# Graph attention finish with division and bias in one VectorE operation per tile and head, and the time-feature biases moved to the second layer's mixing stage

## The chip, the cores and the metric

One core of a Trainium2 chip runs the kernel. The metric is the device time of one execution, in microseconds (us). Engines are named as in the profile: PE is TensorE, DVE is VectorE, ACT is ScalarE, POOL is GpSimd, SP is SyncE.

## The reference

A two-layer graph transformer over 3125 nodes of 256 features and 53125 edges. Each layer adds a graph part and a mixing part to the nodes and then a mixture of experts. Only the parts that the change touches, cut down:

```
# layer 0, graph attention (4 heads of 64)
w   = e / maximum(rowsum, 1e-12)[src]
out = stack([segment_sum(w[:, hd:hd+1] * x[dst], src) for hd in range(4)])
out = elu(out + b)                       # b: L0_gnn_b, 64 values, the same for each head
x   = x + out + mix(xn);  x = x + experts(layernorm(x))

# layer 1, graph adapter
time_feat = relu(edge_attr @ W_time.T + b_time)          # b_time: L1_gnn_b_time
sums      = segment_sum(time_feat, src);  counts = segment_sum(1, src)
node_time_feat = sums / maximum(counts, 1.0)[:, None]
fused = relu(concat([node_feat, node_time_feat]) @ W_fusion.T + b_fusion)
```

## The kernel before

The nodes stay in SBUF as 25 tiles of 125 (`x`, P = 125, T = 25). The program is a row of stages; each is a block of instruction streams, one per engine, with semaphores between them. The class `Stage` closes a block; where a stage owns semaphores, `__exit__` clears them and puts a barrier over all engines.

In order: the first stage (sorting of edges, tables, the mixing part of layer 0); edge aggregation (`edge_aggregation`), in which SP loads slots, POOL gathers table rows, PE forms sums and DVE adds them into `agg`; the finish of the graph attention (`gat_finish`); routing and experts of layer 0 (`moe`); the mixing stage of layer 1 (`l1_keys_values`); its update stage (`l1_update`); routing and experts of layer 1. `edge_aggregation` and `gat_finish` lie within an outer stage "G", which owns the buffer `agg` and no semaphore.

`agg` has 325 columns for each tile: 4 x 64 sums of the heads, 4 of the weights (the denominators), 64 of the time features and 1 of the counts. Aggregation does not add `b_time` to the time features: DVE takes max(product, -b_time) at L863 in place of relu(product + b_time), and the missing count x b_time is added afterwards, for each node.

`gat_finish` does that and the rest, in five chunks of five tiles:
- DVE inverts the denominators (L996, L998), multiplies the heads by them (L1003, one instruction of 1280 columns for each chunk), then for each chunk adds max(o, 0) to x (L1010) and min(exp(o), 1) to x (L1013), and takes the statistics of the chunk before (L1019, one for each tile).
- POOL adds the bias `b` to each divided chunk (L1035), then forms count x b_time (L1038) and adds it to the time sums in `g["time"]` (L1041).
- ACT copies the counts (L1047), takes 1 from x (L1050), and forms exp(o) of each chunk once POOL has added the bias (L1054).
- SP fetches the two biases (L991, L992).

In edge aggregation SP's stream begins with a bias (L781), four copies of the time weights (L784) and the loads of slots (L788), on which POOL's gathers (L808) wait.

The mixing stage of layer 1 goes tile by tile. SP fetches three weight matrices (L1725 to L1727), then the node rows that the experts of layer 0 left in memory (L1732), then weights for later, at the end those of the update stage (L1690). POOL sets two constants and then only passes on that a tile has arrived. DVE centres the key and value weights (L1785 to L1789), and for each tile takes statistics (L1761, L1766), normalises (L1779), sums squares (L1808), inverts (L1774, L1813) and scales keys and values (L1817); PE transposes (L1838), projects (L1846) and multiplies keys by values (L1855). The update stage reads `g["time"]` (L1947, L1957), while its POOL adds biases (L1991); behind it come two exits at once, of the update stage and of the one around it.

## Time and profile before

| what | us |
|---|---|
| median of 3 runs | 2471.17 |
| the three runs | 2468.76, 2471.17, 2474.5 |
| the profiled execution | 2474.35 |
| its span, first to last instruction | 2472.6 |
| finish of the graph attention, on DVE | 1180.56 to 1229.59 |
| mixing stage of layer 1 | 1724.56 to 1876.00 |

The profile is of one execution. Its span starts at 0 with the first instruction, and all times of rows are counted from there. A row of a timeline gives the start, the length, the engine and line, the operation with output and inputs, the count when equal instructions are merged (the length then goes from the first start to the last end), and in brackets how long the engine stood idle before it and what ended that.

### The profile page before, as it was taken

To read this page: it belongs to the slowest core of one execution; us is meant where nothing else is said; L and a number is where in the kernel's file an instruction comes from. 1 tells how busy PE (TensorE), PEld (TensorE's weight loads), DVE (VectorE), ACT (ScalarE), POOL (GpSimd) and SP (SyncE) were. 2 spreads that over 40 slices of the span, in tenths; PEclk is the share of its full clock that TensorE was granted. 3 is DMA by queue.
4 is the path that set the end of the run, shared out by engine and by line. 5 is a ranking of instruction groups with operands and counts; after the bars stand their busy time and mean duration, and the time that the engine had idled before them with its cause. 6 is when DMAs were issued, how large, how long until landed. Compare 5 with 4: busy or idle time off the path is not lost. (4 is left out here: it accounts for less than half of the span.)

```text
span 2472.6 us, 39185 instructions
## 1 busy us (share of the span) xinstructions
PE 1945.0 (79%) x11341; PEld 1588.5 (64%) x11342; DVE 1260.3 (51%) x2633; ACT 583.7 (24%) x1907; POOL 1276.5 (52%) x1150
## 2 busy tenths in 40 slices
PE   0477678830988888888059999996798949999997
PEld 0354357720666666666058999996455749999997
DVE  8511121101788888887953333332774565555553
ACT  0020023300222222222223333332343311111111
POOL 2777777775777777776413444442001124444443
PEclk9985579965999999998559999998898759999999
DMA  7910000001222222224071222221700332222221
GB/s 216 135 24 13 14 14 14 14 14 56 51 59 50 58 50 59 50 58 29 20 240 34 32 38 33 37 34 45 245 0 0 113 91 34 33 33 33 32 33 17
DMA packets 176458, 133.26 MB, mean 54 GB/s; under 512 B 89418, under 2 KB 157719, under 8 KB 176280
## 3 DMA queue, kind: packets, MB, share of 16 engines
q0 software_dynamic: 48896, 50.22, 12.3%
q1 hardware_dynamic: 117952, 81.55, 12.1%
q10 hardware_dynamic: 9558, 0.90, 0.3%
q8 instruction: 21, 0.34, 0.1%
q14 instruction: 31, 0.24, 0.0%
HBM read 91.19 MB, written 43.26 MB: 54 GB/s over the span
## 5 line engine op out<-in xcount | busy, mean ns | idle before, releaser
L459 POOL DMA_INDIRECT slots<-A_pay,A_row_i x416 | 412.6, 992 | 177.4 <-issue 130.6
L808 POOL DMA_INDIRECT D_hg<-table,D_pay x440 | 420.0, 955 | 139.8 <-issue 132.8
L904 PE MATMUL bank<-D_val,D_hot 128*125 128x325 f32 x880 | 284.7, 447 | 3.9 <-issue 2.9
L1590 PEld LDWEIGHTS bank<-E_xT,E_w 128*128 128x128 f32 x2240 | 261.5, 194 | 2.8
L1590 PE MATMUL bank<-E_xT,E_w 128*128 128x128 f32 x2240 | 261.8, 277 | 0.0
L1411 POOL DMA_INDIRECT out_dram<-E_y,M_place x56 | 133.1, 2377 | 224.9 <-DVE E_sel L1424 202.5
L858 DVE TENSOR_TENSOR G_agg<-G_agg,bank 125x325 f32 x440 | 215.5, 490 | 39.4 <-DVE G_agg L858 23.7
L1411 POOL DMA_INDIRECT sums<-E_y,M_place x56 | 119.2, 2129 | 222.9 <-DVE E_y L1509 116.9
L1470 PEld LDWEIGHTS bank<-E_xT,E_w 128*128 128x128 f32 x1792 | 210.1, 193 | 2.8
L1470 PE MATMUL bank<-E_xT,E_w 128*128 128x128 f32 x1792 | 210.3, 276 | 0.0
L1483 PE MATMUL bank<-M_w_out,E_hT 128*128 x896 | 202.8, 379 | 1.2 <-DVE E_y L1509 1.2
L904 PEld LDWEIGHTS bank<-D_val,D_hot 128*125 128x125 f32 x880 | 155.3, 191 | 59.3 <-DVE G_agg L858 14.4
L1528 ACT ACTIVATE E_hT<-bank,M_b 128x128 f32<-128x128 f32 x448 | 121.9, 383 | 265.6 <-PE bank L1470 265.6
L1483 PEld LDWEIGHTS bank<-M_w_out,E_hT 128*128 128x128 f32 x896 | 165.9, 190 | 21.8 <-issue 1.6
L1604 PE MATMUL bank<-M_w_out,E_hT 128*128 x672 | 154.4, 379 | 0.7 <-DVE E_y L1637 0.7
L1400 POOL DMA_INDIRECT E_xt<-xn_rows,M_token x112 | 115.1, 1028 | 55.5 <-issue 31.7
L1604 PEld LDWEIGHTS bank<-M_w_out,E_hT 128*128 128x128 f32 x672 | 123.3, 190 | 15.6 <-issue 1.1
L848 DVE TENSOR_TENSOR D_val<-D_hg,bank 128x1024 f32<-128x1024 f32 x110 | 133.1, 1210 | 0.0
L923 PEld LDWEIGHTS bank<-el,D_hotT 125*128 125x128 f32 x880 | 110.1, 196 | 34.1 <-issue 34.1
L915 PE MATMUL bank<-ident,D_hot 128*125 128x128 f32 x440 | 75.3, 294 | 65.2 <-DVE D_hot L842 65.0
L1507 DVE TENSOR_TENSOR E_y<-bank,M_b 128x256 f32<-128x256 f32 x56 | 23.8, 425 | 201.0 <-PE bank L1483 201.0
L915 PEld LDWEIGHTS bank<-ident,D_hot 128*125 128x125 f32 x440 | 57.6, 191 | 105.9 <-issue 105.6
(345 smaller groups left out, 3111.0 us busy)
## 6 DMA issues: line engine op xcount, KB each, us to landing
W_w_in<-in_L_ffn_w_T SPq DMA_DIRECT2D x32, 341.0 KB
W_w_in<-in_L_ffn_W_T SPq DMA_DIRECT2D x16, 512.0 KB
M_w_out<-in_L_ffn_W_T SPq DMA_DIRECT2D x8, 1024.0 KB
slots<-A_fill SPq DMA_DIRECT2D x8, 935.0 KB, 10.2
D_pay<-slots SPq DMA_DIRECT2D x110, 68.0 KB, 1.9
D_hg<-table,D_pay POOLq DMA_INDIRECT x440, 2.4
slots<-A_pay,A_row_i POOLq DMA_INDIRECT x416
A_pay<-in_edge_attr SPq DMA_DIRECT2D x16, 400.0 KB, 7.7
```

The costliest lines, as they stand in the source:

```text
L459: gp.indirect_dma_start(g["slots"], bass.IndirectOffsetOnAxis(ap=row_i[0:lanes, c:c + 1], axis=0), pay[0:lanes, c, :], None).then_inc(s_sc ...
L808: gp.indirect_dma_start(hg[:, b, j, :], None, g["table"], bass.IndirectOffsetOnAxis(ap=pay[:, b, j, AT + 1:PAY].bitcast(I32), axis=0)).the ...
L848: v.tensor_tensor(val[:, p, :, 0:O_W].rearrange("p j (h f) -> p j h f", h=NH), hg[:, b, :, 0:HD].unsqueeze(2).broadcast_to([128, G, NH, HD ...
L858: v.tensor_tensor(tile_of(agg, window[j]), tile_of(agg, window[j]), bank[4 + j][0:P, 0:VW], ALU.add).then_inc(s_agg, 1)
L904: pe.matmul(bank[4 + j][0:P, 0:VW], hot[:, b % VR, j, :], val[:, b % VR, j, :], start=True, stop=True).then_inc(s_main, 1)
L915: mm = pe.transpose(bank[0][0:P, j * 128:(j + 1) * 128], hot[:, b % VR, j, :], g["ident"][:, :])
L1411: gp.indirect_dma_start(target["rows"], bass.IndirectOffsetOnAxis(ap=place[:, t:t + 1], axis=0), y[:, t % 2, :], None, bounds_check=N - 1, ...
L1470: mm = pe.matmul(hb[b][m // 4][:, m % 4 * 128:(m % 4 + 1) * 128], w1[:, b, c, m * 128:(m + 1) * 128], xT[:, b, c, :], start=c == 0, stop=c ...
L1483: mm = pe.matmul(yb[:, 0:D], hT[:, b, n, :], w_out["t"][:, bass.ds(e, 1), n, :].rearrange("p o f -> p (o f)"), start=n == 0, stop=n == HC - 1)
L1528: o = act.activation(hT[:, b, n, :], hb[b][n // 4][:, n % 4 * 128:(n % 4 + 1) * 128], ACT.Relu, bias=tile_of(w_out["b1"], e)[:, n:n + 1])
L1590: pe.matmul(out, w13[:, b, c, part, m * 128:(m + 1) * 128], xT[:, b, c, :], start=c == 0, stop=c == 1)
L1604: mm = pe.matmul(yb[:, 0:D], hT[:, b, n, :], w_out["t"][:, bass.ds(e, 1), n, :].rearrange("p o f -> p (o f)"), start=n == 0, stop=n == HC - 1)
```

## The change

The outer stage gets a buffer and a semaphore for the bias `b`, which SP fetches at the start of edge aggregation. In `gat_finish` the five divisions become 100 operations, one for each tile and head, of 64 columns: sum x inverse denominator + bias. POOL's additions of the bias go; the exponentials wait for the divisions. The time sums and counts are copied to `g["time"]` in one ACT copy, without b_time; the two POOL instructions that add count x b_time go to the mixing stage of layer 1, behind POOL's loop over the tiles, with their own transfer of b_time.

```diff
@@ build
                 g["agg"] = agg.sb("agg", [P, T, VW])
+                g["gat_bias"], g["s_gat_bias"] = agg.sb("gat_bias", [P, HD]), agg.sem("gat_bias")
@@ edge_aggregation, sync
             sp.dma_start(bt[:, :], a["L1_gnn_b_time"].unsqueeze(0).broadcast_to([128, HD])).then_inc(s_bt, 16)
+            sp.dma_start(g["gat_bias"][:, :], a["L0_gnn_b"].unsqueeze(0).broadcast_to([P, HD])).then_inc(g["s_gat_bias"], 16)
             sp.wait_ge(s_zero, 1)
@@ gat_finish
-        @block.sync
-        def _(sp):
-            sp.dma_start(bias[:, :], a["L0_gnn_b"].unsqueeze(0).broadcast_to([P, HD])).then_inc(s_b, 16)
-            sp.dma_start(bt[:, :], a["L1_gnn_b_time"].unsqueeze(0).broadcast_to([P, HD])).then_inc(s_bt, 16)
...
             v.wait_ge(s_den, 2)
+            v.wait_ge(g["s_gat_bias"], 16)
 
             def divide(c):
-                t = slice(c * CH, (c + 1) * CH)
-                v.tensor_tensor(heads(t), heads(t), den[:, t, :].unsqueeze(3).broadcast_to([P, CH, NH, HD]),
-                                ALU.mult).then_inc(s_o, 1)
+                for t in range(c * CH, (c + 1) * CH):
+                    for h in range(NH):
+                        cols = slice(h * HD, (h + 1) * HD)
+                        o = v.scalar_tensor_tensor(out=agg[:, t, cols], in0=agg[:, t, cols], scalar=den[:, t, h:h + 1],
+                                                   in1=bias[:, :], op0=ALU.mult, op1=ALU.add)
+                o.then_inc(s_o, 1)
@@ gat_finish, gpsimd
             gp.memset(one_less[:, :], -1.0).then_inc(s_const, 1)
-            gp.wait_ge(s_b, 16)
-            for c in range(T // CH):
-                t = slice(c * CH, (c + 1) * CH)
-                gp.wait_ge(s_o, c + 1)
-                gp.tensor_tensor(heads(t), heads(t), bias[:, :].unsqueeze(1).unsqueeze(1).broadcast_to([P, CH, NH, HD]),
-                                 ALU.add).then_inc(s_ob, 1)
-            gp.wait_ge(s_bt, 16)
-            gp.tensor_tensor(extra[:, :, :], bt[:, :].unsqueeze(1).broadcast_to([P, T, HD]),
-                             agg[:, :, O_C:VW].broadcast_to([P, T, HD]), ALU.mult).then_inc(s_extra, 1)
-            gp.wait_ge(s_extra, 1)
-            gp.tensor_tensor(g["time"][:, :, 0:HD], agg[:, :, O_T:O_C], extra[:, :, :], ALU.add)
@@ gat_finish, scalar
-            act.copy(g["time"][:, :, HD:HD + 1], agg[:, :, O_C:VW])
+            act.copy(g["time"][:, :, :], agg[:, :, O_T:VW])
...
-                act.wait_ge(s_ob, c + 1)
+                act.wait_ge(s_o, c + 1)
@@ l1_keys_values, sync
             sp.dma_start(wo[:, :, :], a["L1_mix_w_out_T"].rearrange("(k p) f -> p k f", p=128)).then_inc(s_w, 16)
+            sp.dma_start(bt[:, :], a["L1_gnn_b_time"].unsqueeze(0).broadcast_to([P, HD])).then_inc(s_bt, 16)
@@ l1_keys_values, gpsimd
             over_rounds(gp, step, T // R - 1, R, T % R + R)
+            gp.wait_ge(s_bt, 16)
+            gp.tensor_tensor(extra[:, :, :], bt[:, :].unsqueeze(1).broadcast_to([P, T, HD]),
+                             g["time"][:, :, HD:HD + 1].broadcast_to([P, T, HD]), ALU.mult).then_inc(s_extra, 1)
+            gp.wait_ge(s_extra, 1)
+            gp.tensor_tensor(g["time"][:, :, 0:HD], g["time"][:, :, 0:HD], extra[:, :, :], ALU.add)
```

The order of instructions at three places. First DVE in the finish (`F_den` holds the inverse denominators, `G_agg` is `agg`), before:

```order
L994 UNCONDITIONAL_BRANCH
L996 TENSOR_SCALAR F_den<-G_agg 125x100
L998 RECIPROCAL F_den<-F_den 125x100
L1003 TENSOR_TENSOR G_agg<-G_agg,F_den 125x5x256 x5
L1010 SCALAR_TENSOR_TENSOR x_nodes<-G_agg,x_nodes 125x1280
L1013 SCALAR_TENSOR_TENSOR x_nodes<-F_low,x_nodes 125x1280
L1010 SCALAR_TENSOR_TENSOR x_nodes<-G_agg,x_nodes 125x1280
L1013 SCALAR_TENSOR_TENSOR x_nodes<-F_low,x_nodes 125x1280
```

and with the change, whose lines are numbered 5 to 9 lower there:

```order
L985 UNCONDITIONAL_BRANCH
L987 TENSOR_SCALAR F_den<-G_agg 125x100
L989 RECIPROCAL F_den<-F_den 125x100
L997 SCALAR_TENSOR_TENSOR G_agg<-G_agg,F_den,G_gat_bias 125x64 x100
L1005 SCALAR_TENSOR_TENSOR x_nodes<-G_agg,x_nodes 125x1280
L1008 SCALAR_TENSOR_TENSOR x_nodes<-F_low,x_nodes 125x1280
L1005 SCALAR_TENSOR_TENSOR x_nodes<-G_agg,x_nodes 125x1280
L1008 SCALAR_TENSOR_TENSOR x_nodes<-F_low,x_nodes 125x1280
```

Five instructions over 1280 columns have become 100 over 64; what follows is the same.

Then POOL from the end of aggregation to routing (the rows ISA belong to the exits of stages), before:

```order
L117 ISA
L1028 UNCONDITIONAL_BRANCH
L1030 MEMSET F_one_less 125x1
L1035 TENSOR_TENSOR G_agg<-G_agg,F_bias 125x5x256 x5
L1038 TENSOR_TENSOR F_extra<-F_bt,G_agg 125x1600
L1041 TENSOR_TENSOR time<-G_agg,F_extra 125x25x64
L114 UNCONDITIONAL_BRANCH
L117 ISA
L1180 UNCONDITIONAL_BRANCH
L1184 IOTA R_lane_one 125x1
L1186 IOTA R_pair_no 125x50
L1192 TENSOR_TENSOR R_coded<-R_at_tile,R_pair_no 125x10x56 x5
```

and with the change:

```order
L117 ISA
L1023 UNCONDITIONAL_BRANCH
L1025 MEMSET F_one_less 125x1
L114 UNCONDITIONAL_BRANCH
L117 ISA x2
L1164 UNCONDITIONAL_BRANCH
L1168 IOTA R_lane_one 125x1
L1170 IOTA R_pair_no 125x50
L1176 TENSOR_TENSOR R_coded<-R_at_tile,R_pair_no 125x10x56 x5
```

The seven TENSOR_TENSOR of the finish are gone, and the exit behind it has two ISA rows for one.

Last, SP at the start of edge aggregation and POOL in the mixing stage of layer 1, with the change (`K_time_bias` is b_time):

```order
L114 UNCONDITIONAL_BRANCH
L780 UNCONDITIONAL_BRANCH
L782 DMA D_bt<-in_L_gnn_b_time 128x64
L783 DMA G_gat_bias<-in_L_gnn_b 125x64
L786 DMA D_wt<-in_L_gnn_W_time_T 32x64 x4
L790 DMA D_pay<-slots 128x136 x8
L1052 DMA W_w_in<-in_L_ffn_W_T 128x1024 x4
```

```order
L1733 MEMSET K_dots 128x512
L1734 MEMSET K_eps 125x1
L96 UNCONDITIONAL_BRANCH
L96 ISA
L96 REGISTER_ALU
L96 COMPARE_AND_BRANCH
L1741 TENSOR_TENSOR K_extra<-K_time_bias,time 125x1600
L1744 TENSOR_TENSOR time<-time,K_extra 125x25x64
L114 UNCONDITIONAL_BRANCH
L117 ISA
L1972 UNCONDITIONAL_BRANCH
```

On SP the row `G_gat_bias` is new, ahead of the time weights and the loads of slots. On POOL the two TENSOR_TENSOR rows are new, behind the loop over the tiles (the L96 rows).

## Rows read from the trace of the kernel before

**Rows 1.** Part 2 of the page: busy tenths in 40 slices.
```profile
PE   0477678830988888888059999996798949999997
...
DVE  8511121101788888887953333332774565555553
```

**Rows 2.** Busy times by stretch: us, PE, PEld, DVE, ACT, POOL, then PEclk, DMA share, GB/s.
```profile
1180.50:1229.70 49.20, 0.00 (x0) 0.00 (x0) 48.79 (x42) 12.88 (x11) 27.07 (x8) 0.50 0.01 1
1724.00:1876.00 152.00, 125.87 (x474) 71.81 (x474) 100.31 (x236) 51.73 (x130) 0.56 (x2) 0.89 0.36 111
```

**Rows 3.** Timeline of DVE in the finish: start, us, engine, line, operation [idle before <- releaser].
```profile
1181.67 14.58 DVE L1003 TENSOR_TENSOR G_agg<-G_agg,F_den 125x1280 f32<-125x1280 f32 x5
1196.17 3.91 DVE L1010 SCALAR_TENSOR_TENSOR x_nodes<-G_agg,x_nodes 125x1280 f32<-125x1280 f32 x1
...
1208.15 4.48 DVE L1013 SCALAR_TENSOR_TENSOR x_nodes<-F_low,x_nodes 125x1280 f32<-125x1280 f32 x1
...
1214.20 1.47 DVE L1010 SCALAR_TENSOR_TENSOR x_nodes<-G_agg,x_nodes 125x1280 f32<-125x1280 f32 x1
...
1217.11 1.73 DVE L1019 BATCH_NORM_STATS2 stats<-x_nodes 125x6 f32<-125x256 f32 x5
...
1226.23 3.36 DVE L1019 BATCH_NORM_STATS2 stats<-x_nodes 125x6 f32<-125x256 f32 x10
1230.42 0.20 DVE L145 TENSOR_TENSOR mv<-stats 125x25 f32<-125x25 f32 x1 [0.83 <-PEq L118]
```

**Rows 4.** The divisions as a line (min/median/max ns), then POOL and ACT in the finish.
```profile
L1003 DVE TENSOR_TENSOR G_agg<-G_agg,F_den x5: 1486/3910/4009, 1181.7 to 1192.3; 125x1280 f32<-125x1280 f32 x5
...
1202.61 4.16 POOL L1038 TENSOR_TENSOR F_extra<-F_bt,G_agg 125x1600 f32<-125x1600 f32 x1
1202.68 1.27 ACT L1054 ACTIVATE F_low<-G_agg 125x1280 f32<-125x1280 f32 x1 [2.64 <-POOL G_agg L1035]
...
1206.85 4.44 POOL L1041 TENSOR_TENSOR time<-G_agg,F_extra 125x1600 f32<-125x1600 f32 x1
```

**Rows 5.** First stage, DVE: timeline of 25 small operations, then their line (min/median/max ns).
```profile
43.27 4.62 DVE L208 SCALAR_TENSOR_TENSOR A_cum<-A_cum,A_tot,A_onehot 128x50 f32<-128x50 f32 x25
...
L208 DVE SCALAR_TENSOR_TENSOR A_cum<-A_cum,A_tot,A_onehot x50: 264/432/599, 43.3 to 63.4; 128x50 f32<-128x50 f32 x25, 128x366 f32<-128x366 f32 x25
```

**Rows 6.** Timeline of DVE in the first layer's routing: ten small operations.
```profile
1232.11 3.32 DVE L1204 TENSOR_SCALAR R_xn<-x_nodes,mv,rstd 125x256 f32<-125x256 f32 x10 [0.27 <-ACT rstd L1375]
```

**Rows 7.** Timeline of DVE behind the double exit of the second layer.
```profile
1952.42 0.20 DVE L145 TENSOR_TENSOR mv<-stats 125x25 f32<-125x25 f32 x1 [1.10 <-PEq L118]
```

**Rows 8.** Start of edge aggregation on SP; then its gathers, by line, on POOL.
```profile
603.45 0.35 SPq L781 DMA_DIRECT2D D_bt<-in_L_gnn_b_time  x1
603.89 2.70 SPq L784 DMA_DIRECT2D D_wt<-in_L_gnn_W_time_T  x4
...
L808 POOL DMA_INDIRECT D_hg<-table,D_pay x440 | 420.0, 955 | 139.8 <-issue 132.8 <-DVE D_val L848 7.0
```

**Rows 9.** Timeline of the mixing stage: DVE's start; later SP, DVE and PE.
```profile
1732.80 2.29 DVE L1785 TENSOR_REDUCE K_mean<-K_wkv 128x32 f32<-128x2048 f32 x1 [19.53 <-DMA K_wo<-in_L_mix_w_out_T]
...
1780.43 0.40 SPq L1690 DMA_DIRECT2D L_wd<-in_L_gnn_W_down_T  x1
...
1784.50 0.40 DVE L1779 TENSOR_SCALAR K_xn<-x_nodes,mv,rstd 125x256 f32 x1
...
1785.97 1.22 DVE L1808 TENSOR_REDUCE K_var<-K_sq 125x16 f32<-125x1024 f32 x1 [0.39 <-ACT K_sq L1901]
...
1787.93 1.29 DVE L1817 TENSOR_TENSOR K_kvn<-bank,K_var 125x512 f32<-125x512 f32 x2
...
1790.09 1.88 PE L1846 MATMUL bank<-K_wkv,K_xT 128*125 128x512 f32 x4
```

**Rows 10.** Timeline of the update stage's start: POOL beside DVE.
```profile
1878.60 1.62 POOL L1991 TENSOR_TENSOR U_xb<-U_xn,L_bo 125x256 f32<-125x256 f32 x2 [0.46 <-DVE U_tm L1957]
...
1879.47 0.90 DVE L1955 TENSOR_SCALAR U_xn<-x_nodes,mv,rstd 125x256 f32<-125x256 f32 x1
```

More of the change, by code:

```diff
@@ L976, in gat_finish @@
         den = st.sb("den", [P, T, NH])
-        bias = st.sb("bias", [P, HD])
+        bias = g["gat_bias"]
         low = st.sb("low", [P, T, NH * HD])
         one_less = st.sb("one_less", [P, 1])
-        bt = st.sb("bt", [P, HD])
-        extra = st.sb("extra", [P, T, HD])
-        s_b, s_bt, s_den, s_o, s_ob, s_exp, s_less, s_x, s_const, s_extra = (st.sem(n) for n in (
-            "bias", "time_bias", "den", "o", "o_bias", "exp", "x_less_1", "x", "const", "extra"))
+        s_den, s_o, s_exp, s_less, s_x, s_const = (st.sem(n) for n in ("den", "o", "exp", "x_less_1", "x", "const"))
         block = st.block()
-        def heads(t):
-            return agg[:, t, 0:O_W].rearrange("p t (h f) -> p t h f", h=NH)
-        @block.sync
-        def _(sp):
-            sp.dma_start(bias[:, :], a["L0_gnn_b"].unsqueeze(0).broadcast_to([P, HD])).then_inc(s_b, 16)
-            sp.dma_start(bt[:, :], a["L1_gnn_b_time"].unsqueeze(0).broadcast_to([P, HD])).then_inc(s_bt, 16)
         @block.vector
@@ L1714, in l1_keys_values @@
         gm = st.sb("gm", [128, KV // 128, D])
+        bt = st.sb("time_bias", [P, HD])
+        extra = st.sb("extra", [P, T, HD])
+        s_bt, s_extra = st.sem("time_bias"), st.sem("extra")
         s_y = st.sems("y", R)
```

## The prediction

> **What bounds the kernel now.** I read the page first. Its busy shares and the forty slices [rows 1] show a program in stages: TensorE leads almost everywhere. It shows 0 in three slices, and in the last of these, near 1200 us, DVE shows 9. The chain of waits on the page reaches back only to the last expert stage, so it says nothing of this place; I asked for stretches instead. The change touches three. Edge aggregation (603 to 1180.5) has its own limit, read off below. In the finish of the graph attention (1180.5 to 1229.7) [rows 2] PE does nothing, DVE is busy 48.79 of 49.20 us, POOL 27.07, ACT 12.88: every microsecond taken from DVE's sequence there comes off the total. In the mixing stage of the second layer (1724 to 1876) PE is busy 125.87 of 152.00 us and POOL 0.56.
>
> The timeline of the finish [rows 3] then shows how DVE spends it. Five divisions take from 1181.67 to 1196.17, 14.50 us. The adds and statistics take from 1196.17 to the end of the last, 1226.23 + 3.36 = 1229.59, which is 33.42 us. The reader is to see that the same instruction has two prices: L1010 takes 3.91 us while POOL works, and 1.47 us from 1214.20 on, when POOL's last instruction (1206.85 + 4.44 = 1211.29) is over [rows 3, 4]. ACT's last instruction had ended at 1202.68 + 1.27 = 1203.95 already, and L1013 at 1208.15 still took 4.48, so POOL is the cause and not ACT. The fastest division took 1.49 us, the median one 3.91 [rows 4]: the two engines take turns there, and of such a 3.9 us about 1.4 is DVE's own.
>
> **Divisions, with the bias in them: +5.1 us.** 5 instructions of 1280 columns become 100 of 64 columns, each with a scalar read from a column. The trace holds the same operation in the same form: 25 of 50 columns run from 43.27 for 4.62 us, the shortest 0.264 long, so one starts every (4.62 - 0.264) / 24 = 0.182 us; the longest, of 366 columns, is 0.599 long [rows 5]. The slope is 0.335 / 316 = 1.06 ns a column, so 64 columns cost 0.182 + 14 x 0.00106 = 0.196 us, and a hundred 19.6 us. Against 14.50 that is +5.1. Lower bound: TENSOR_SCALAR of 256 columns, 10 in 3.32 us with the last 0.41 long, start every 0.323 us; less 192 columns that is 0.124, so 12.4 us in all [rows 6]. Upper bound: no overlap at all, 0.264 + 0.015 = 0.279 each, 27.9 us. I take 0.196, since it is the same operation, operand kinds and nearly the same width.
>
> That row says that small pieces are dear: of the 0.196 us only 64 x 0.00106 = 0.068 is columns. The Trainium skill has a rule that speaks against this edit: VectorE: DVE Perf Modes, section The TRN2 errata, says that a fixed latency is paid per instruction and advises tiles of at least 512 elements. The row agrees, with about 0.13 us fixed. Another page, Vector Engine (DVE) Microarchitecture Reference, section Measured stream behaviour on trn2, puts the fixed part at about 75 ns; by that one operation would be an estimated 0.142 us, a hundred 14.2 us, and the total 5.4 us lower than by the row. The row decides the sum.
>
> **Adds and statistics: -10.6 us.** POOL no longer computes in this stage, so each of the five pairs should cost what the undisturbed ones do: 1214.20 to 1217.11, 2.91 us. A group of five statistics costs 3.36 (ten) - 1.73 (five) = 1.63 [rows 3]. From 1214.20 to 1229.59, 15.39 us, lie three pairs and four groups; with the other two pairs and the first group that is 15.39 + 5.82 + 1.63 = 22.84 us against 33.42. Bounds: nothing gained (if something else slowed them) to 10.6. I take all of it, since three of the five pairs already show the price.
>
> **ACT's longer copy and the moved waits: 0.** The copy of the time sums grows from 25 to 1625 columns; L1054 does 1280 in 1.27 us [rows 4], so it takes about 1.6. The five x - 1 behind it (6.4 us) then end near 1188.7 and the exponentials follow the divisions, the last near 1202.6, while the add that needs it comes after 1218. This hides under DVE's sequence; without that cover it would cost at most 1.6. The bias, fetched in aggregation now, is there hundreds of microseconds early.
>
> **Stage exit: +0.3 us.** The outer stage now owns a semaphore, so its exit adds a clear and a barrier (one more ISA row on POOL). At a single exit DVE stands 0.83 us ahead of L145 [rows 3]; at a double one, in the second layer, 1.10 [rows 7]. The difference is 0.3; bounds 0 and 1.10.
>
> **One more transfer on SP ahead of aggregation: +0.4 us.** SP issues L781, the four of L784, then the first load of slots, on which POOL's first gather waits. The 440 gathers keep POOL busy 420.0 us and stand 132.8 in issue and only 7.0 behind DVE [rows 8]: POOL paces this stage, so a later first load shifts it all. The new issue stands between L781 and L784, which start 0.44 apart. I take 0.4; bounds 0 (if the 2.70 us of L784 holds a stall that absorbs it) and 0.44. On SP in the finish two issues go, worth nothing: DVE does not wait for them.
>
> **The two POOL instructions in the mixing stage: +0.7 us.** They can start when the last rows have arrived. SP waits for the same event with L1690, at 1780.43 [rows 9]. In the finish they were recorded as 4.16 and 4.44 us [rows 4], each with a DVE step of 1.4 inside; alone about 2.8 and 3.1. So they hold POOL from 1780.5 to 1783.3 and from 1783.4 to 1786.5. Who is behind? In the update stage TENSOR_SCALAR L1955 takes 0.90 us beside POOL's two additions of 1878.60 to 1880.22, where L1779, of the same shape, takes 0.40 undisturbed [rows 9, 10]: it waits for POOL's instruction to end. Here that is L1779 at 1784.50: held to about 1786.5, 2.0 us late. DVE has 0.39 idle before L1808, so the products' input L1817 comes 1.7 late; it ended at 1789.2 and PE's next L1846 starts at 1790.09, 0.9 of slack. PE's instructions stand end to end there, so what is left, 0.7, is not won back. Bounds: 0 (no overlap with L1779) and, if every DVE instruction stands while POOL computes, 8.6 - 0.4 - 0.9 = 7.3. The extra issue on SP, 0.4, delays loads of rows; DVE's first instruction, at 1732.80, waits for wo, which is issued ahead of it, so it costs nothing [rows 9].
>
> For this term the rows show the one-input instruction held, and none of a reduction or a PSUM operand beside POOL. The Trainium skill, SBUF — State Buffer, section Who interferes with whom, says that the pair of ports which DVE shares with GpSimd is locked for a whole instruction, and that reductions never ask for it; by that the small price holds.
>
> **Sum.** 5.1 - 10.6 + 0.3 + 0.4 + 0.7 = -4.1 us. The profiled execution took 2474.35 (span 2472.6), so it would become 2470.2. It lies 3.2 above the median of the three runs shown, 2471.17; from that median I forecast **2467.1 us**, 0.17% less. A measurement of this kernel tells about 0.2%, 4.9 us, from no change, so this counts as within it.
>
> **Rivals.**
> - *Cheap small operations.* They overlap like TENSOR_SCALAR: 12.4 us for the hundred, so -2.1 - 10.6 + 1.4 = -11.3, 2459.9. For it: [rows 6]. Against: [rows 5], the same operation. Chance 0.08. By the page's 75 ns it would be an estimated -9.5, 2461.7.
> - *Dear small operations: slower.* Each holds DVE for its whole duration of 0.279 us: 27.9 us, so +13.4 - 10.6 + 1.4 = +4.2, 2475.4. It decides from 0.237 us apiece, where 100 of them eat the 10.6 less 1.4. Against: [rows 5], where the next one starts well before the one ahead ends; for it only that a row of agg is 325 words long, an odd step, which those instructions lack. Chance 0.04.
> - *The collision moves along.* POOL's 8.6 us in the mixing stage stop all of DVE: 7.3 for 0.7, so +2.5, 2473.7. For it: TENSOR_TENSOR and SCALAR_TENSOR_TENSOR wait too [rows 3]. Against: the large DVE instructions of that loop read PSUM or reduce. Chance 0.05.
> - *The tail does not shrink,* since something other than POOL slowed it: +6.5, 2477.7. Against: the 4.48 us with ACT idle. Chance 0.03.
>
> **How the numbers follow.** The forecast case keeps 0.80. Its terms give -5.2 (mixing stage free, 0.19 apiece) to -2.5 (mixing stage 2), and the measurement adds some 1.5 either way: 2464.5 to 2470.2. About a third of it, 0.24, lies beyond -4.9. Faster by over 0.2%: 0.24 + 0.08 = 0.32. Slower by over 0.2%: the tail's 0.03, 0.02 of the dear ones, 0.01 of the collision, 0.06. Within: 0.62. The range takes in the whole forecast case, the upper half of the cheap rival below it, and ends above at no change: 2461.5 to 2471.0. Left out are some 0.04 of the cheap rival, the 0.12 of the other three and a few hundredths of the measurement.
>
> **What would show it.** Right: a hundred instructions in 19.6 us, no DVE add above 1.5 us, the finish at about 44.4 us instead of 49.9 (1180.5 to 1230.4), the first gather 0.4 later, one L1779 of about 2.4 us. Wrong: a division phase under 15 or over 24 us; adds of 4 us with POOL idle; L1808 or L1817 stretched in the mixing stage; a PE gap of several microseconds there; or a DVE gap marked issue among the hundred.

## The result

The kernel before took 2470.56 us (median of 20 runs), the changed one 2466.59 us (20 runs): ratio 0.9985, 95% interval 0.9978 to 0.9991, so 4.0 us less, between 2.2 and 5.4. A second series of the changed kernel gave 2467.74 against 2472.57, ratio 0.9981 (0.9972 to 0.9990). The forecast was 4.1 us less, 2467.1, with 2461.5 to 2471.0 as its range; the difference is under the 0.2% that counts as told apart, which was its likeliest case (0.62).

### The profile page after: what moved, and what is told of

Same layout as the page of the kernel before. It is cut to its first block and busy times, and to the rows that moved or that the text cites. A ratio compares the mean times of both kernels' runs of the same rounds, so it can differ in the third digit from the quotient of the medians.

```text
span 2462.9 us, 39287 instructions
## 1 busy us (share of the span) xinstructions
PE 1934.9 (79%) x11341; PEld 1581.0 (64%) x11342; DVE 1255.8 (51%) x2728; ACT 584.0 (24%) x1907; POOL 1253.8 (51%) x1145
```

## The profile after

Busy times by stretch of the changed kernel, the finish and the mixing stage of the second layer, in the columns of [rows 2]:

```profile
1175.72:1220.37 44.65, 0.00 (x0) 0.00 (x0) 43.35 (x137) 14.08 (x11) 0.10 (x1) 0.50 0.00 0
...
1715.57:1868.56 152.99, 126.66 (x474) 72.16 (x474) 100.56 (x236) 51.80 (x130) 6.78 (x4) 0.89 0.37 111
```

POOL went from 27.07 us of the finish to 0.10, and from 0.56 us of the mixing stage to 6.78. DVE still has no gap worth the name in the finish. Its timeline there, against [rows 3]:

```profile
1175.78 0.26 DVE L987 TENSOR_SCALAR F_den<-G_agg 125x100 f32<-125x100 f32 x1 [0.95 <-PEq L118]
1176.07 0.78 DVE L989 RECIPROCAL F_den<-F_den 125x100 f32<-125x100 f32 x1
1176.88 19.68 DVE L997 SCALAR_TENSOR_TENSOR G_agg<-G_agg,F_den,G_gat_bias 125x64 f32<-125x64 f32 x100
1196.48 1.49 DVE L1005 SCALAR_TENSOR_TENSOR x_nodes<-G_agg,x_nodes 125x1280 f32<-125x1280 f32 x1
1198.00 1.49 DVE L1008 SCALAR_TENSOR_TENSOR x_nodes<-F_low,x_nodes 125x1280 f32<-125x1280 f32 x1
...
1216.02 3.36 DVE L1014 BATCH_NORM_STATS2 stats<-x_nodes 125x6 f32<-125x256 f32 x10
1220.42 0.20 DVE L145 TENSOR_TENSOR mv<-stats 125x25 f32<-125x25 f32 x1 [1.04 <-PEq L118]
```

The hundred take 19.60 us from 1176.88 to the first add (14.50 before). From there to the end of the last statistics, 1216.02 + 3.36 = 1219.38, it is 22.90 us (33.42 before), and every add takes 1.47 to 1.49. ScalarE's timeline shows its longer copy, which ends long before the hundred do, and the last exponential:

```profile
1175.85 1.57 ACT L1031 COPY time<-G_agg 125x1625 f32<-125x1625 f32 x1 [6.68 <-POOL F_one_less L1025]
1177.32 6.37 ACT L1034 ACTIVATE x_nodes<-x_nodes,F_one_less 125x1280 f32<-125x1280 f32 x5
...
1196.60 1.27 ACT L1038 ACTIVATE F_low<-G_agg 125x1280 f32<-125x1280 f32 x1 [2.65 <-DVE G_agg L997]
```

That one ends at 1197.87, and the fifth pair of adds needs it at 1214.61. The start of edge aggregation on SP, against [rows 8], then the two POOL instructions that moved, with the one-input DVE instruction beside them:

```profile
602.12 0.35 SPq L782 DMA_DIRECT2D D_bt<-in_L_gnn_b_time  x1
602.51 0.33 SPq L783 DMA_DIRECT2D G_gat_bias<-in_L_gnn_b  x1
602.89 1.71 SPq L786 DMA_DIRECT2D D_wt<-in_L_gnn_W_time_T  x4
```
```profile
1773.62 2.91 POOL L1741 TENSOR_TENSOR K_extra<-K_time_bias,time 125x1600 f32<-125x1600 f32 x1 [57.48 <-DMA x_nodes<-sums]
1776.61 3.31 POOL L1744 TENSOR_TENSOR time<-time,K_extra 125x1600 f32<-125x1600 f32 x1
```
```profile
1774.81 1.29 DVE L1810 TENSOR_TENSOR K_kvn<-bank,K_var 125x512 f32<-125x512 f32 x2
1776.01 0.67 DVE L1772 TENSOR_SCALAR K_xn<-x_nodes,mv,rstd 125x256 f32 x1
```

L1772 ran 0.27 us longer than its undisturbed 0.40: it waited for L1741, which ends at 1776.53, and got through before L1744. L1810, which reads PSUM, lies wholly inside L1741 and shows the 1.29 us of [rows 9]; L1801, a reduction that starts at 1777.47 inside L1744, takes its 1.22 us too.

The profiled executions differ by 9.7 us in span, 2472.6 to 2462.9. A table of stages shows where, and how much of it is the change. Each number is from one profiled execution: the end of the first stage (SP's first instruction of the aggregation), the aggregation up to DVE's first instruction of the finish, the finish from there to L145, the idle time that stands ahead of L145, the mixing stage from its first transfer to POOL's first instruction of the update stage, and the first gather of the aggregation after its start, with what the four time-weight transfers took on SP in brackets.

| kernel | first stage | aggregation | finish | idle ahead of L145 | mixing stage | first gather |
|---|---|---|---|---|---|---|
| before | 603.45 | 577.1 | 49.86 | 0.83 | 152.19 | 6.35 (2.70) |
| before_again | 601.86 | 574.0 | 49.72 | 0.70 | 152.49 | 5.46 (1.77) |
| fuse_only | 604.62 | 576.4 | 50.51 | 1.06 | 152.74 | 5.73 (1.71) |
| after | 602.12 | 573.7 | 44.64 | 1.04 | 152.99 | 5.72 (1.71) |
| after_again | 602.05 | 574.5 | 44.64 | 1.04 | 152.14 | 5.65 (1.71) |
| move_only | 603.55 | 573.8 | 44.02 | 0.70 | 151.31 | 5.40 (1.77) |
| two_large | 603.59 | 574.4 | 39.07 | 1.04 | 152.29 | 5.68 (1.71) |
| late_bias | 602.48 | 574.9 | 38.86 | 0.83 | 152.71 | 6.16 (2.59) |
| small_ts | 602.49 | 575.6 | 41.48 | 1.20 | 152.55 | 6.71 (2.72) |
| small_tt | 603.74 | 576.1 | 38.74 | 1.20 | 152.63 | 6.64 (2.61) |
| k_pool8 | 602.21 | 575.2 | 44.63 | 1.04 | 156.96 | 5.77 (1.71) |
| table_bias | 603.01 | 574.9 | 33.10 | 0.68 | 152.52 | 5.70 (2.32) |
| copy_last | 604.46 | 574.5 | 31.69 | 0.67 | 153.26 | 5.53 (2.24) |
| no_third | 602.34 | 574.2 | 31.68 | 0.67 | 152.39 | 5.65 (2.32) |

Of the 9.7 us, 5.2 is the finish. The first stage (1.3), which the change does not touch, and the aggregation (3.4) give 4.8 more, and all that lies behind the finish takes 0.3 back. First stage and aggregation move by 3 us between executions of whatever kernel: the kernel before itself shows 577.1 and 574.0.

## The experiments

**Theory:** what is saved is saved by taking POOL out of the finish; the fused instructions pay for themselves only as far as they make that possible. **Rival:** the fusion saves, by one pass over the data in place of two. Two kernels divide the change between them, the others put another form in a part's place or add to one suspected cost.

**before_again** is the kernel before, without an edit.

> The kernel before once more, for the spread of one profiled execution. If the aggregation's 3.5 us less after the change belong to the change, this execution shows 577 us again from the aggregation's first SP instruction to the finish; if they are the spread of that stage (its gathers and stores compete in the DMA queues), it shows some other length, by 2 us or more off 577.06. The finish, which has no DMA in it to speak of, should repeat within 0.3 us of 49.86, the last mixing stage of the attention layer (from K's first SP instruction to U) within 0.5 of 152.19.

2469.79 us in its one execution. The aggregation took 574.0 us, so its 3.5 us less after the change are spread; finish and mixing stage repeat within 0.14 and 0.3. A finish can be read to 0.15 us from one profile, the whole kernel cannot.

**move_only**: the time bias goes to the mixing stage as in the change, with ACT's longer copy, and the rest stays as before.

```diff
 (gat_finish, gpsimd)
-            gp.wait_ge(s_bt, 16)
-            gp.tensor_tensor(extra[:, :, :], ..., ALU.mult).then_inc(s_extra, 1)
-            gp.wait_ge(s_extra, 1)
-            gp.tensor_tensor(g["time"][:, :, 0:HD], agg[:, :, O_T:O_C], extra[:, :, :], ALU.add)
 (l1_keys_values, gpsimd: the four lines of the change)
```

> Only the time bias moves to the mixing stage; the division stays five wide operations on VectorE and the head bias five on GpSimd. Theory A (the port: what is saved in the finish is saved because no GpSimd operation is left beside VectorE's adds): the adds fall to 1.47 to 1.49 us each and the ten take 14.8, the divisions stay at 14.5 in all, the finish ends at 44.2 us or less, so 5.5 to 6 under before, and the whole kernel takes 2465 us, as good as or better than the whole change. Theory B (the division and the bias in one instruction are what saves): the finish stays at 49 to 50 us. The first mixing stage pays nothing over 0.5 us for the two operations that it takes.

2466.80 against 2473.05, ratio 0.9972 (0.9961 to 0.9983). Its finish takes 44.02 us, 0.6 less than that of the whole change. Timelines of DVE and of POOL in it:

```profile
1178.49 14.59 DVE L1002 TENSOR_TENSOR G_agg<-G_agg,F_den 125x1280 f32<-125x1280 f32 x5
1193.00 3.91 DVE L1009 SCALAR_TENSOR_TENSOR x_nodes<-G_agg,x_nodes 125x1280 f32<-125x1280 f32 x1
1196.94 3.88 DVE L1012 SCALAR_TENSOR_TENSOR x_nodes<-F_low,x_nodes 125x1280 f32<-125x1280 f32 x1
1200.75 1.48 DVE L1009 SCALAR_TENSOR_TENSOR x_nodes<-G_agg,x_nodes 125x1280 f32<-125x1280 f32 x1
```
```profile
1180.78 18.70 POOL L1034 TENSOR_TENSOR G_agg<-G_agg,F_bias 125x1280 f32<-125x1280 f32 x5 [3.34 <-DMA F_bias<-in_L_gnn_b]
```

The bias additions on POOL end at 1199.48; only the first pair of adds still shares the port, and pays 4.8 us more than the pairs behind it (3.91 + 3.88 against 1.48 + 1.49, where these overlap a little). My expectation that all ten would take 14.8 us overlooked that pair. It did not fit the 44.2 us that stood beside it either: divisions of 14.5 and undisturbed adds make a finish of some 39 us. That the stage still came near 44.2 is because the divisions' 14.59 and that pair's 4.8 together come to what the hundred cost. The mixing stage had 0.5 us as its limit; its loop lost 0.65 (below).

**fuse_only**: the changed kernel, with the two time-bias instructions kept at the head of POOL's part of the finish, and ACT's copy as before.

```diff
 (gat_finish, gpsimd, behind the memset)
+            gp.wait_ge(s_bt, 16)
+            gp.tensor_tensor(extra[:, :, :], ..., ALU.mult).then_inc(s_extra, 1)
+            gp.wait_ge(s_extra, 1)
+            gp.tensor_tensor(g["time"][:, :, 0:HD], agg[:, :, O_T:O_C], extra[:, :, :], ALU.add)
 (l1_keys_values: without the four lines)
```

> The hundred fused operations without the move: GpSimd multiplies and adds the time bias at the start of the finish, beside them. Theory A: the port is lost in turns; GpSimd holds it some 6 us in all, the hundred take 19.7 to 26 us, the finish 45 to 51 us, near before or up to 1 us longer, so by itself the fusion is worth between -5 and +1. Within A, if GpSimd keeps it for its whole instruction even against operations of 64 columns, the hundred take 25.5 (19.7 and 2.8 and 3.1) and the finish 50.5. Theory B (small operations with a pointer scalar slip through beside GpSimd, as a one-column copy did in the mixing stage): the hundred stay at 19.7, the finish at 44.7.

2473.29 against 2473.05, ratio 1.0003 (0.9994 to 1.0012): the fusion by itself is worth nothing. DVE's timeline, then POOL's:

```profile
1182.11 25.54 DVE L1004 SCALAR_TENSOR_TENSOR G_agg<-G_agg,F_den,G_gat_bias 125x64 f32<-125x64 f32 x100
1207.58 1.47 DVE L1012 SCALAR_TENSOR_TENSOR x_nodes<-G_agg,x_nodes 125x1280 f32<-125x1280 f32 x1
```
```profile
1184.39 3.01 POOL L1034 TENSOR_TENSOR F_extra<-F_bt,G_agg 125x1600 f32<-125x1600 f32 x1 [3.34 <-DMA F_bt<-in_L_gnn_b_time]
1187.48 3.44 POOL L1037 TENSOR_TENSOR time<-G_agg,F_extra 125x1600 f32<-125x1600 f32 x1
```

25.54 - 19.68 = 5.86 us more, for 3.01 + 3.44 = 6.45 of POOL: its instructions push the small ones aside for nearly their whole time, and take almost no longer themselves than in the mixing stage (2.91 and 3.31 above), where among wide DVE instructions they took 4.16 and 4.44 [rows 4]. The Trainium skill, SBUF — State Buffer, section Who interferes with whom, has this as a lock that is held for a whole instruction; the 5.86 agree. Together the two kernels settle the question for the finish: against before_again the move saves 5.7 us alone, the fusion costs 0.8 alone, and 0.6 beside the move. Some 0.3 of each of these two costs is the stage exit with its extra semaphore (1.04 to 1.06 for 0.70), which comes with the fused kernel's bias and not with the form of its instructions.

**two_large**: the changed kernel with division and bias as two wide DVE instructions for each group of five tiles, the group behind divided ahead of each addition.

```diff
-                for t in range(c * CH, (c + 1) * CH):
-                    for h in range(NH):
-                        ...
-                        o = v.scalar_tensor_tensor(..., scalar=den[:, t, h:h + 1], in1=bias[:, :], ...)
+                v.tensor_tensor(heads(t), heads(t), den[:, t, :]...broadcast_to([P, CH, NH, HD]), ALU.mult).then_inc(s_div, 1)
+            def add_bias(c):
+                v.wait_ge(s_div, c + 1)
+                v.tensor_tensor(heads(t), heads(t), bias[:, :]...broadcast_to([P, CH, NH, HD]), ALU.add).then_inc(s_o, 1)
```

> The changed kernel with division and bias as two wide VectorE operations of 1280 columns per group of five tiles in place of twenty of 64. If such an operation beside nothing takes what the adds of 1280 columns take now (1.48 us), the ten take 14.8 us in place of 19.68 and the finish 39.8 in place of 44.65: 4.9 us faster than the change, 9 faster than before. If two-input operations on broadcast operands run at half that pace (2.9 us, as the divisions beside GpSimd did), the ten take 29 and the finish is 9 us longer than the change's.

2463.60 against 2473.05, ratio 0.9966 (0.9954 to 0.9978); the finish takes 39.07 us, 5.6 less than the change's. DVE's timeline:

```profile
1179.10 2.90 DVE L999 TENSOR_TENSOR G_agg<-G_agg,F_den 125x1280 f32<-125x1280 f32 x2
1181.92 1.49 DVE L1005 TENSOR_TENSOR G_agg<-G_agg,G_gat_bias 125x1280 f32<-125x1280 f32 x1
...
1193.13 1.48 DVE L1012 SCALAR_TENSOR_TENSOR x_nodes<-G_agg,x_nodes 125x1280 f32<-125x1280 f32 x1
```

The ten take 14.03 us (1179.10 to 1193.13), 1.40 each, because one starts before the one ahead has ended; I had put 1.48. Two passes of 1280 columns are cheaper than one pass in pieces of 64.

**small_ts** and **small_tt** ask what such a piece is made of. Both leave the head bias out.

```diff
 (small_ts)
+                        o = v.tensor_scalar(agg[:, t, cols], agg[:, t, cols], den[:, t, h:h + 1], None, ALU.mult)
 (small_tt)
+                        o = v.tensor_tensor(agg[:, t, cols], agg[:, t, cols], den[:, t, h:h + 1].broadcast_to([P, HD]), ALU.mult)
```

> The changed kernel with its hundred fused operations as multiplications by a pointer scalar alone; the head bias is left out of the output. What a small operation's 0.197 us is made of: if the second operand is what makes it dear (it reads 64 columns of a bias as well), the hundred take 12 to 15 us and the finish 37 to 40; if it is a fixed part and an advance of about one column a nanosecond, which all kinds share, they take 19 to 20 and the finish 44.5 as before the edit.

> The changed kernel with the hundred as tensor-by-tensor multiplications by the reciprocal, broadcast over 64 columns; the head bias is left out. Same question, from the other side: with a second operand that is a stream in place of a pointer scalar. If the pointer scalar costs a start of its own, the hundred are cheaper than the fused ones, 14 to 17 us; if two inputs and 64 columns are all there is to it, 19 to 20; the wide form of the same takes 1.40 us for 1280 columns, 0.070 for 64, so whatever the hundred take over 7.0 us is what a hundred starts cost.

2463.35 and 2464.53 us in one execution each. The row of the hundred in the one and in the other:

```profile
1179.18 16.36 DVE L997 TENSOR_SCALAR G_agg<-G_agg,F_den 125x64 f32<-125x64 f32 x100
```
```profile
1180.96 13.63 DVE L997 TENSOR_TENSOR G_agg<-G_agg,F_den 125x64 f32<-125x64 f32 x100
```

From the first to the instruction behind them that is 0.163 and 0.135 us apiece, against 0.196 for the fused form. The wide TENSOR_TENSOR took 1.40 us for 1280 columns, so 64 of them cost 0.070 and the start of a small one 0.065. For the fused form, if its columns go at the same pace, it is 0.196 - 0.070 = 0.126. These two kinds differ by nearly two in what a start costs. Neither end of my question (12 to 15, or 19 to 20) held for TENSOR_SCALAR, and TENSOR_TENSOR came in a little under its lower case (14 to 17).

**k_pool8**: the changed kernel with six more POOL instructions in the mixing stage, behind the two.

```diff
+            for n in range(6):
+                gp.tensor_tensor(scratch[:, :, :], bt[:, :]..., g["time"][:, :, HD:HD + 1]..., ALU.mult).then_inc(s_extra, 1)
+                gp.wait_ge(s_extra, n + 2)
```

> The changed kernel with six more GpSimd operations of 125x1600 in the mixing stage behind the two that it moved there, into a buffer that nobody reads; about 18 us of GpSimd beside two or three tiles of that stage's loop. Theory A (the two that moved cost nothing because VectorE waits for TensorE in that loop more than GpSimd holds it up): with six more the stage grows by 0 to 3 us over 153.0, and rows of VectorE's one-input operations stretch to 2 or 3 us. Theory B (what GpSimd holds is paid in full): the stage grows by 10 us or more, and the two that moved cost some 5 us that the spread of the stage hides. With theory B the comparison of the stage in six profiles (151.3 to 153.0 with or without the two) is the evidence against, so A is expected.

2472.83 us in its one execution; the mixing stage took 156.96 us, 4.0 more than in the change and some 4.5 more than the mean of the others. Neither theory's number: POOL's 24 us are far from paid in full, but four instructions of L1777 were held, to 2.3 to 2.6 us each, and four tiles passed at 6.09 us instead of 4.55. What the two alone cost, the other profiles say, since each held that DVE instruction for another time. Five tiles of the loop, from the one with the held instruction on, between starts of DVE's PSUM multiplication: 22.82 us undisturbed (before), 22.82 where it took 0.27 longer (after), 23.47 where 1.87 longer (move_only), 24.11 where 2.50 longer (small_ts). That last one, on DVE and on POOL:

```profile
1773.74 1.29 DVE L1809 TENSOR_TENSOR K_kvn<-bank,K_var 125x512 f32<-125x512 f32 x2
1774.95 2.90 DVE L1771 TENSOR_SCALAR K_xn<-x_nodes,mv,rstd 125x256 f32 x1
...
1780.37 1.29 DVE L1809 TENSOR_TENSOR K_kvn<-bank,K_var 125x512 f32<-125x512 f32 x2
```
```profile
1771.40 2.91 POOL L1740 TENSOR_TENSOR K_extra<-K_time_bias,time 125x1600 f32<-125x1600 f32 x1 [56.14 <-DMA x_nodes<-sums]
1774.39 3.31 POOL L1743 TENSOR_TENSOR time<-time,K_extra 125x1600 f32<-125x1600 f32 x1
```

L1771 starts at 1774.95 and ends 0.15 us behind POOL, at 1777.85. The loop takes up about 1.2 us of such a delay and passes on the rest: 0, 0.65, 1.29. Which it is depends on where in the tile the last rows of x land. Over the ten profiles with the two instructions and no more, that instruction was lengthened by 0.24 to 0.96 us in four, which lost nothing, and by 1.87 to 2.96 in six, which lost 0.65 to 1.73; the mean loss of the ten is 0.8. In the stage's whole length it does not show: ten profiles with the two instructions and no more lie at 151.3 to 153.3, three without at 152.2 to 152.7.

**table_bias** puts the head bias elsewhere: each node's weights sum to one after the division, so a bias in the rows of the feature table comes out as the bias. It needs every node to have an edge.

```diff
 (front, tensor)
-                    mm = pe.matmul(ps_h[b][0:P, 0:TAB + NH], xT[:, b, c, :], w72[:, c, :], start=c == 0, stop=c == 1)
+                    pe.matmul(ps_h[b][0:P, 0:TAB + NH], xT[:, b, c, :], w72[:, c, :], start=c == 0, stop=False)
+                mm = pe.matmul(ps_h[b][0:P, 0:TAB + NH], g["ones"][0:1, 0:P], gat_b, start=False, stop=True)
 (gat_finish: five wide divisions; POOL's bias additions are gone; time bias as in the change)
 (outer stage and SP of edge aggregation: without the bias's semaphore and transfer)
```

> Another place for the head bias: the weights of a node's edges sum to one after the division, so the bias can stand in each node's row of the feature table. A third matmul of one row in the table's accumulation adds it in the first stage, 25 times, on TensorE; the finish is left with five wide divisions on VectorE and nothing on GpSimd; the time bias moves as in the change. Then ScalarE's chain (1.6 us copy, 6.4 us of x less 1, the first exponential 1.3) sets the first add at 9.4 us after the start of the finish, adds and statistics take 22.9 and the exit 0.7: 33.0 us, 16.7 less than before and 11.6 less than the change. The first stage pays for 25 matmuls of 72 columns, 0 if its loop waits for something else, 3 us at most. The kernel takes 2454 to 2458 us. Rival: the first stage's loop is set by TensorE and by the wait between its matmuls and the next, and gives back more than 5 us.

2458.36 against 2472.85, ratio 0.9943 (0.9929 to 0.9956). The finish takes 33.10 us as expected; the kernel, put at 2454 to 2458, lies just above that. On DVE:

```profile
1179.02 7.10 DVE L998 TENSOR_TENSOR G_agg<-G_agg,F_den 125x1280 f32<-125x1280 f32 x5
1187.43 1.49 DVE L1005 SCALAR_TENSOR_TENSOR x_nodes<-G_agg,x_nodes 125x1280 f32<-125x1280 f32 x1 [1.31 <-ACT F_low L1038]
```

For the first time DVE waits: the bracket names the exponential, late behind ScalarE's copy and its five x - 1. The third matmul was not small change either: the table's loop on PE ends 37 us later (below). I had put 3 us at most. It costs nothing of that size because POOL's scatters, whose last one starts at 592 to 595 us, set the end of the first stage: aggregation starts 9.8 us behind it in each profile.

**copy_last** moves that copy behind the exponentials, **no_third** then leaves the third matmul out, and with it the head bias.

```diff
 (copy_last: gat_finish, scalar)
-            act.copy(g["time"][:, :, :], agg[:, :, O_T:VW])
             ...
                 act.activation(low[:, t, :], agg[:, t, 0:O_W], ACT.Exp).then_inc(s_exp, 1)
+            act.copy(g["time"][:, :, :], agg[:, :, O_T:VW])
```

> The version with the bias in the table rows, with ScalarE's copy of the time columns moved from ahead of its ten activations to behind them. Its first add waited 1.31 us for the first exponential behind that copy of 1.6; without it the exponential is ready at 7.8 us after the start of the finish, before the five divisions end at 8.1, so the first add starts at once: the finish takes 31.8 us in place of 33.1 and the kernel 1.3 us less than that version's 2458.4 against 2472.9 before, some 15.8 less than before.

> The version before it without its third matmul in the table's accumulation; everything else stays, the loaded row of the bias too. The head bias is left out of the output. Open is why that version and the one before it took 14.5 and 13.9 us less than before where their finish is 16.6 and 18.1 us shorter. Theory A (the 25 matmuls and the transfer of the bias's row delay the first stage, whose end was at 603.0 and 604.5 us where eleven other profiles show 601.9 to 604.6): without the matmuls the first stage ends 1 us or more earlier and the kernel takes 16 to 18 us less than before, 2455 to 2456.5 against 2472.5. Theory B (the medians differ from the sum of the stages by spread of the aggregation and of the runs): the first stage ends within 601.9 to 604.6 as before and the kernel takes 13 to 16 less. The finish stays at 31.7 in both; the granted clock of the first stage falls back to what the kernel before shows if the matmuls were what held it up.

copy_last: 2458.64 against 2472.57, ratio 0.9946 (0.9932 to 0.9959). The wait is gone and the finish 1.4 us shorter, 31.69, yet the kernel took 13.9 us less than before where 15.8 was expected, no more than table_bias: 1.4 us is less than the intervals are wide. no_third: 2454.81 against 2471.57, ratio 0.9937 (0.9923 to 0.9950), finish 31.68, first stage 602.34. That its median lies 16.8 under before and copy_last's 13.9 speaks for theory A (the matmuls cost something), but the intervals overlap and 602.34 lies within what kernels without the matmuls show. The scatters themselves bound it: the 88 from 98 to 212 us, beside which the table's loop runs, take 113.8 us in table_bias and 114.6 in copy_last, and 113.3 to 113.7 in ten profiles without the third matmul. So it cost the first stage 1.3 us at most; whether it cost the kernel anything stays open.

**late_bias** is two_large with the bias's semaphore taken in the stage that encloses the outer one, and its transfer issued behind the first expert weights.

```diff
-                g["gat_bias"], g["s_gat_bias"] = agg.sb("gat_bias", [P, HD]), agg.sem("gat_bias")
+                g["gat_bias"], g["s_gat_bias"] = agg.sb("gat_bias", [P, HD]), weights.sem("gat_bias")
```

> The version with two wide operations, with the head bias's semaphore taken in the enclosing stage and its transfer issued behind the first expert weights. If the change's extra semaphore in the stage around the finish is what makes the idle time at its exit 1.04 to 1.20 us in five profiles where it is 0.68 to 0.83 in four without it, the exit here shows 0.7 again and the finish 38.7; the first gather comes 5.4 us after the start of the stage (0.3 earlier). If the exit is longer for another reason (fewer operations left in the finish), it stays at 1.0.

2462.75 us in its one execution. The idle time ahead of L145 is 0.83, the finish 38.86 us: 0.2 of the change's exit cost came off. My 0.7 and 38.7 were 0.1 to 0.2 short. The first gather was at 6.16, not 5.4, because the time-weight transfers took 2.59 us there; how to compare it stands below.

**after_again** repeats the changed kernel beside the versions above.

> The changed kernel once more, beside the versions below. Its aggregation stage was 573.6 us long where the kernel before showed 577.1 in one execution and 573.9 in the next, so its 3.5 us less are spread and not the change: here 573 to 577. The finish repeats at 44.65 within 0.1, the mixing stage lies between 151.3 and 153.0, the first gather comes 5.7 us after the start of the aggregation, or 6.7 where the time-weight transfers stall.

All four as expected: aggregation 574.5, finish 44.64, mixing stage 152.14, first gather 5.65 (a little earlier than put).

## Why the prediction was right, and where it was not

- **Divisions, +5.1.** Measured 19.60 us from the first to the next instruction, 0.196 each, as worked out from [rows 5]. The same operation in the same form at another width, with the slope from its own longest member, was the right row. The bounds were real: TENSOR_SCALAR did take less (0.163), but more than the 0.124 that its row [rows 6] gave less the columns.
- **Adds and statistics, -10.6.** 22.90 us against 22.84 worked out. fuse_only, whose adds have no POOL beside them, shows 1.47 from the first on: it is POOL.
- **ACT's copy, 0.** 1.57 us, hidden. In table_bias, where the divisions take 7.1 us, the same copy is on the path and costs 1.4: the cover was named and its removal priced.
- **Stage exit, +0.3.** 1.04 against 0.83, or 0.70 in before_again: +0.2 to +0.3. All seven profiles with the extra semaphore in the outer stage show 1.04 to 1.20, the seven others 0.67 to 0.83. The semaphore's stage is told apart from its transfer by late_bias alone, with 0.83.
- **Transfer on SP, +0.4.** The term was slightly too large, and the two profiles shown first mislead: the first gather came 0.6 us *earlier* (5.72 for 6.35), as if a stall in L784 had absorbed the transfer. The stall, 0.5 to 1.0 us, comes and goes in any kernel. Less what the weight transfers took, the first gather stands at 3.6 to 3.7 us in before, before_again, move_only and late_bias, at 3.9 to 4.1 in the seven with the transfer: +0.3 to 0.4, with the stall and without it. The closest pair is two_large (3.97) and late_bias (3.57). But table_bias, copy_last and no_third, which have no such transfer either, stand at 3.3 to 3.4, so kernels without it differ by 0.3 among themselves. That the later gather lengthens the aggregation by as much is not shown: it takes 575.1 us in the mean of the seven with the transfer and 574.8 in the seven without, and single ones spread over 3 us. The lower bound of 0 rested on an absorption that does not happen.
- **POOL in the mixing stage, +0.7.** The step that missed in this execution. It set POOL's start at 1780.5 from SP's event in the trace of before and L1779 at 2.4 us. POOL started at 1773.62, 58.1 us after the stage's first transfer, where SP's event in before came at 55.9; it met the loop in another phase, L1772 took 0.67 us instead of the 2.4 named among the signs, and nothing was lost. The mechanism and its slack held: of the 1.87, 2.50 and 2.96 us by which that instruction was lengthened in move_only, small_ts and copy_last, the loop absorbed 1.2 each time, where 0.39 + 0.9 = 1.3 had been worked out. What I gave as one value is one that arrival decides, between 0 and 1.7 us; that its mean over ten profiles, 0.8, lies next to the 0.7 is luck, as 0.7 was worked out for one phase.
- **Sum.** Finish -5.2, as put (-10.6 + 5.1 + 0.3); the 44.4 us among the signs left the exit's 0.3 out, and 44.64 was measured. With +0.3 on SP and 0 to 1.7 in the mixing stage the median's -4.0 fits, but its interval cannot tell these apart. That it came within 0.1 us of the forecast is chance at that width.

What the prediction did not see is that the two halves of the change do not pull together. It priced the fusion at +5.1 and the emptier port at -10.6, and did not ask which edit empties the port. Moving the time bias does nearly all of it; the fused form takes away POOL's additions, worth 4.8 us on one pair of adds, and charges 5.1 for it. Those 5.1 are counted from divisions that POOL was slowing as well: with POOL idle the same five take 7.10 us (table_bias), not 14.5. Against that the hundred are 12.5 us dearer, which is why two wide passes (14.03) beat them.

## What to carry to other kernels

Price each half of a change alone, on the stage that bounds it: here one half brought everything, and the other has a better form, two wide instructions, that saves 5.6 us more of the finish. On DVE, split by columns only as far as a start is cheap beside them; at 64 columns the start of the fused form was two thirds of it. And ask whether a term can be added where the data is made, on an engine with time to spare: with the bias in the table's rows, and the time bias moved, the kernel took 14 us less than before, though the 25 small matmuls made PE's loop 37 us longer, because POOL sets the pace there.

## What the runs showed of the hardware that was not expected

- A start costs differently by kind of DVE instruction, at 64 columns of f32 on 125 partitions: 0.135 us for TENSOR_TENSOR with a broadcast operand, 0.163 for TENSOR_SCALAR and 0.196 for SCALAR_TENSOR_TENSOR with a scalar from a column. The Trainium skill, Vector Engine (DVE) Microarchitecture Reference, section Measured stream behaviour on trn2, has about 75 ns fixed; the first comes near it (0.065), the fused form does not (0.126).
- The same POOL instruction takes 3.01 us among small DVE instructions, 2.91 in the mixing stage, and 4.16 among wide ones [rows 4]: in these rows, who pays for the shared port depends on the width of DVE's pieces.
- The 25 one-row matmuls slowed the table's loop far beyond their own 0.7 us each. PE in before, then in copy_last:

```profile
130.21 1.92 PE L585 MATMUL bank<-A_xn 125*128 125x257 f32 x4
...
137.15 1.03 PE L585 MATMUL bank<-A_xn 125*128 125x257 f32 x4
...
164.09 1.03 PE L585 MATMUL bank<-A_xn 125*128 125x257 f32 x4
```
```profile
129.12 1.92 PE L588 MATMUL bank<-A_xn 125*128 125x257 f32 x4
132.55 0.69 PE L594 MATMUL bank<-time,ones 1*125 1x72 f32 x2
...
201.33 1.92 PE L588 MATMUL bank<-A_xn 125*128 125x257 f32 x4
```

In before the same four matmuls take 1.92 us until 136 us and 1.03 from then on, nearly the ratio of the engine's two levels (1.2 and 2.4 GHz); with the third matmul they take 1.92 to the loop's end, at 201 instead of 164. The granted clock does not show it: it reads 1.00 (2.4 GHz) in before from 120 to 137, at the slower pace, and in both kernels from 137 to 160. Behind the loop it differs. Busy times by stretch of before, then of copy_last:

```profile
120.00:137.00 17.00, 14.71 (x48) 10.27 (x47) 2.07 (x5) 2.98 (x13) 13.04 (x14) 1.00 0.12 25
137.00:160.00 23.00, 18.43 (x104) 13.67 (x105) 4.23 (x10) 6.80 (x32) 17.52 (x19) 1.00 0.13 29
200.00:220.00 20.00, 14.42 (x34) 8.16 (x35) 3.41 (x8) 1.47 (x4) 14.02 (x16) 0.50 0.06 13
```
```profile
137.00:160.00 23.00, 20.71 (x63) 14.81 (x62) 2.07 (x5) 3.26 (x15) 17.52 (x19) 1.00 0.09 21
200.00:220.00 20.00, 17.21 (x45) 9.42 (x45) 0.00 (x0) 4.24 (x12) 14.32 (x15) 1.00 0.08 17
```

In no_third both are as in before. So here only the durations of equal matmuls say at which pace the engine ran, not a granted clock of 1.00; that it was the clock and not something else that slowed them is inferred from the ratio alone. Why the loop with the third matmul stayed at the slower pace was not tried.
